# Both tiles' transposes in one burst ahead of the scores, the ninth key block spilled into a bank of scores

## The chip, the cores and the metric

One core of a Trainium2 chip. The time is the device time of one launch in microseconds (us); lower is better.

## The reference

One transformer layer on x of shape (4, 1024, 128), in float32. The change touches the attention alone.

```
x = x + attention(layernorm(x))          # 16 heads of 64, causal
    s = (q * scale) @ k.T                # per batch and head, 1024 x 1024
    p = where(j > i, 0, exp(s - max_j s))    # the maximum is over all keys, masked ones too
    out = (p @ v) / (sum_j p + 1e-8);  y = out @ Wo + bo
x = x + moe(layernorm(x))                # 8 experts, 4 of them picked by groups, and a shared one
```

## The kernel before

**Tiling.** Two heads of one batch form a pair (64 partitions each); there are PAIRS = 32 pairs. Queries stand in tiles of 128 rows, eight to a head. A *block* treats two query tiles of one head: a long one (slot 0) and a short one (slot 1), which by causality need 9 key blocks of 128 keys together (0 and 7, 3 and 4, 1 and 6, 2 and 5: `GROUPS`, each for both heads, so two blocks to a group). A pair is BLOCKS = 8 blocks, numbered on through all pairs (256).

**The steps of a block.** TensorE computes scores of a tile against all 1024 keys into two banks, `s_ps[slot]` (six matmuls a tile, two row halves of the array at a time, since float32 numbers are split into a high and a low part). DVE takes the row maximum over all 1024 columns (`row_max`, L726), and adds the mask on the diagonal block (`mask`, L732). ACT takes exp of only the key blocks that the tile needs, into `probs`, with the row's sum (`exps`, L507, an ACTIVATE and a read of its sum). DVE adds an epsilon (`denominators`, L737) and inverts (`invert`, L743), POOL multiplies `probs` by the inverse (`scale`, L424). Two blocks later TensorE transposes each key block as two halves of 64 rows (`transposes`, L1022) into `turned`, two banks that hold eight key blocks, ACT copies it to `probsT` (`take_T`, L516), and TensorE multiplies by the values (`values`, L1047), a half of a group's products in each block.

**The order on TensorE**, written out in the loop at L1142: transposes of the short tile of block - 2, scores of the long tile, scores of the short tile, transposes of the long tile of block - 2, one *unit* (a fill of q, k or v of the next pair at L962 and L971, or a half of the output projection, L971), and half a group's `values` (L1047). Since `turned` holds one tile at a time, the long tile's transposes wait until the short tile's are copied, and the next block's the other way round.

**The order on ACT** (L578): the copy of the long tile's transposes, `exps` of both tiles, the copy of the short tile's transposes of block - 1, `take_unit` (the unit's copy out of its bank), and in two blocks of eight `take_heads` (L530). **On DVE** (L837): first row maximum, denominators, mask, inverse of the block before, second row maximum, mask, and then additions, statistics and routing where a table puts them.

**Who waits for whom on TensorE:** `scores_of` (L989) waits for the exponential that last read its slot (`exp_done`); `transposes` for POOL's scaling (`scaled`) and ACT's copies (`t_taken`).

Of the kernel before, what the change touches and what calls it, by code (L numbers as in the profile page):

```python
# [11 lines left out]
P = 128  # L12
BANK = 512
# [8 lines left out]
BLOCKS = STEPS // 2  # L22

FIRST_T, SECOND_T = 1, 0
P_SLOTS = 6
# [49 lines left out]
def build(nc, x, Wq, Wkv, Wo, bo, gate_wT, bias, Wg, Wu, Wd, Wg_s, Wu_s, Wd_s, out):  # L75
    B, N, D = x.shape
    INNER = Wq.shape[1]
    DH = 64
# [22 lines left out]
    with ctx:  # L101
# [103 lines left out]
        m_ps = pb("m_ps", [P, BANK])  # L205

        down_ps = [o_ps, m_ps]

# [189 lines left out]
        def _(pool):  # L398
# [64 lines left out]

            for all_turned in t_ready:
                pool.wait_ge(all_turned, PAIRS * BLOCKS)
            for g in range(GROUPS_F):
# [9 lines left out]
        def _(sc):  # L476
# [26 lines left out]
            def exps(block, k):  # L503
                s, t = 2 * block + k, tile_of(block, k)
                at_least(sc, t_ready[k], block - P_SLOTS // 2 + 1)
# [5 lines left out]
            def take_T(block, k):  # L511
                group, t = block // 2, tile_of(block, k)
                row = GROUPS[group % 4][0] + 1 if k == 0 else 0
                at_least(sc, pv_done, group - 1)
                sc.wait_ge(t_ready[k], block + 1)
                nc.scalar.copy(  # L516
                    probsT[group % 2][:, row:row + t + 1, block % 2, :].rearrange("p j (r q) -> p r j q", r=2),
                    turned[:, :, 0:(t + 1) * DH].rearrange("p r (j q) -> p r j q", q=DH)).then_inc(t_taken[k], 1)

# [49 lines left out]
            def take_extra(n, e):  # L569
# [5 lines left out]
                else:  # L575
                    take_weights(i, m_ps[0:E * TB, 0:P])

            for n in range(PAIRS):  # L578
                for e in range(BLOCKS):
                    block = n * BLOCKS + e  # L580
                    if (n, e) in EXTRAS:
                        take_extra(n, e)
                    if block >= 2:
                        take_T(block - 2, SECOND_T)
                    exps(block, 0)
                    exps(block, 1)
                    if block >= 1:
                        take_T(block - 1, FIRST_T)
                    take_unit(n, e)
                    if n == PAIRS - 1 and e in HIGH_T:  # L590
                        take_high(HIGH_T.index(e))
                    if e == 7:
                        take_heads(n, 0)
                    elif n > 0 and e == 3:
                        take_heads(n - 1, 1)
# [12 lines left out]
            take_T(end - 2, SECOND_T)  # L608
            take_T(end - 1, FIRST_T)
            take_T(end - 1, SECOND_T)  # L610

# [43 lines left out]
        def _(dve):  # L655
# [181 lines left out]
            for n in range(PAIRS):  # L837
                for e in range(BLOCKS):
                    block = n * BLOCKS + e
                    if n == 0:  # L840
                        for b, c, _ in LATER_X.get(e, ()):
                            normalise(b, c)
                    row_max(block, 0)
                    if block > 0:
                        denominators(block - 1)
                    mask(block, 0)
                    if block > 0:
                        invert(block - 1)
                    row_max(block, 1)
# [35 lines left out]
            add(PAIRS - 1, 0)  # L885
            for all_turned in t_ready:
                dve.wait_ge(all_turned, PAIRS * BLOCKS)
            nc.vector.memset(probs[2][I:P, :], 0.0).then_inc(f_padded, 1)
# [48 lines left out]
        def _(pe):  # L937
# [71 lines left out]
            def transposes(block, k):  # L1009
                slot = (2 * block + k) % P_SLOTS  # L1010
                pe.wait_ge(scaled[k], block + 1)
                if block == 0:
                    pe.wait_ge(v_taken, 2)
                if k == FIRST_T:
                    at_least(pe, t_taken[SECOND_T], block)
                else:
                    pe.wait_ge(t_taken[FIRST_T], block + 1)
                for j in range(tile_of(block, k) + 1):
                    for r in range(2):

                        rows = slice(r * DH, (r + 1) * DH)
                        last = nc.tensor.transpose(turned[:, r, j * DH:(j + 1) * DH],  # L1022
                                                   probs[slot][rows, tile_cols(j)], ident[rows, rows])
                last.then_inc(t_ready[k], 1)

            def values(group, second):
# [4 lines left out]
                if not second:  # L1031
                    for taken in t_taken:
                        pe.wait_ge(taken, 2 * group + 2)
# [161 lines left out]

            end = PAIRS * BLOCKS
            transposes(end - 2, FIRST_T)
            values(PAIRS * 4 - 2, False)
            transposes(end - 2, SECOND_T)
            pe.wait_ge(added, 2 * PAIRS - 2)  # L1200
            project(PAIRS - 1, 0)
            transposes(end - 1, FIRST_T)
            values(PAIRS * 4 - 2, True)
            transposes(end - 1, SECOND_T)
            pe.wait_ge(exp_done, PAIRS * STEPS - 1)
# [8 lines left out]

            for taken in t_taken:
                pe.wait_ge(taken, PAIRS * BLOCKS)
            for g in range(GROUPS_F):
# [42 lines left out]
```

## Time and profile before

| | |
|---|---|
| median of 3 runs | 1247.43 us (1244.0 to 1248.03) |
| the profiled execution | 1244.8 us, its span 1243.0 us |
| granted TensorE clock | 0.996 |
| busy: PE, PE weight loads | 1209.0 us (97%), 891.2 us (72%) |
| busy: DVE, ACT, POOL | 964.8 (78%), 883.6 (71%), 676.4 (54%) |

PE is TensorE's matmuls and PEld its weight loads, which overlap the matmuls before them. A matmul's record is longer than the step to the next matmul, as they are pipelined; so the distance between two starts is the better measure of a step.

### The profile page before, as it was taken

The page shows a single profiled execution, that of the slowest core. Times are in us where ns is not written, and L with a number is a line of the kernel's source. Part 1 is how long each engine was busy: PE and PEld are TensorE (multiplying, and loading weights), DVE is VectorE, ACT ScalarE, POOL GpSimd, SP SyncE. Part 2 cuts the span into 40 slices and gives each one's busy share as a digit, 9 for nine tenths or more (in the row PEclk, how much of TensorE's full clock was granted, in tenths as well). Part 3 has the DMA queues.
Part 4 walks back from the last instruction along what each step waited for, and adds up shares of the span by engine and source line. Part 5 has one row for each costly group of instructions (what it writes and reads, how often), then busy time and mean ns, then how long its engine had stood idle before and what let it go on. Part 6 is the DMA issues. An engine that isn't in the chain of part 4 may idle for free.

```text
span 1243.0 us, 36053 instructions
## 1 busy us (share of the span) xinstructions
PE 1209.0 (97%) x14376; PEld 891.2 (72%) x14376; DVE 964.8 (78%) x1951; ACT 883.6 (71%) x1885; POOL 676.4 (54%) x814
## 2 busy tenths in 40 slices
PE   6899999999999999999999999999999999998998
PEld 3677777777777777777777777677767777765887
DVE  8877777777777777777878778887877787776885
ACT  4777777777777777777787767777777777785221
POOL 2665555555555656555555446555554565553463
PEclk9999999999999999999999999999999999999999
DMA  5222121211222222212120222121202222122231
GB/s 150 52 52 53 45 52 44 52 36 36 53 53 52 53 52 53 53 44 50 47 51 22 50 52 52 45 53 45 52 20 53 53 52 52 44 62 69 77 105 58
DMA packets 39157, 66.84 MB, mean 54 GB/s; under 512 B 8080, under 2 KB 18640, under 8 KB 38992
## 3 DMA queue, kind: packets, MB, share of 16 engines
q1 hardware_dynamic: 34768, 62.45, 20.2%
q8 instruction: 115, 1.88, 0.6%
q10 hardware_dynamic: 4224, 2.10, 0.6%
q14 instruction: 50, 0.41, 0.1%
HBM read 13.54 MB, written 2.23 MB: 13 GB/s over the span
## 4 chain that ended last, share of the span: by engine, by line
PE 88%; DVE 8%; ACT 2%; issue 1%; POOL 1%; DMA 0%; DVEq 0%; ACTq 0%
PE s_ps L1006 30%; PE o_ps L1047 19%; PE turned L1022 14%; PE m_ps L971 10%; PE m_ps L962 10%; DVE neg_max L726 2%; ACT probs L507 1%; PE m_ps L1192 1%; PE s_ps L1164 1%; PE o_ps L1192 1%; PE s_ps L1166 1%; PE s_ps L1165 1%; DVE heads L895 1%; DVE s_ps L732 1%; DVE probs L900 0%
## 5 line engine op out<-in xcount | busy, mean ns | idle before, releaser
L726 DVE TENSOR_REDUCE neg_max<-s_ps 128x1 f32<-128x1024 f32 x512 | 621.2, 1213 | 227.2 <-PE s_ps L1006 226.7
L424 POOL TENSOR_SCALAR probs<-probs,rden 128x128 f32<-128x128 f32 (+7 forms) x512 | 376.4, 749 | 472.6 <-DVE rden L743 472.6
L516 ACT COPY probsT<-turned 128x128 f32<-128x128 f32 (+7 forms) x512 | 325.6, 636 | 198.3 <-PE turned L1022 196.4
L507 ACT ACTIVATE probs<-s_ps,neg_max 128x1024 f32<-128x1024 f32 (+7 forms) x512 | 380.4, 744 | 51.9 <-DVE s_ps L732 30.8
L1047 PE MATMUL o_ps<-probsT,v 128*64 128x128 f32 (+1 forms) x3456 | 294.8, 309 | 1.5 <-ACT heads L530 1.5
L1022 PEld LDWEIGHTS turned<-ident,probs 64*128 64x128 f32 x4608 | 203.6, 138 | 109.1 <-issue 69.8
L1047 PEld LDWEIGHTS o_ps<-probsT,v 128*64 128x64 f32 x3456 | 212.8, 137 | 95.2 <-issue 71.8
L1022 PE MATMUL turned<-ident,probs 64*128 64x64 f32 x4608 | 240.1, 228 | 3.4 <-POOL probs L424 3.3
L1006 PE MATMUL s_ps<-k_high,q_high 64*128 64x512 f32 x512 | 232.9, 455 | 5.3 <-ACT probs L507 5.0
L1006 PE MATMUL s_ps<-k_high_swap,q_high_swap 64*128 64x512 f32 x512 | 233.2, 455 | 3.3 <-ACT probs L507 3.0
L1006 PE MATMUL s_ps<-k_low_swap,q_high_swap 64*128 64x512 f32 x512 | 201.4, 393 | 0.0
L1006 PE MATMUL s_ps<-k_low,q_high 64*128 64x512 f32 x512 | 201.3, 393 | 0.0
L1006 PE MATMUL s_ps<-k_high,q_low 64*128 64x512 f32 x512 | 200.8, 392 | 0.0
L1006 PE MATMUL s_ps<-k_high_swap,q_low_swap 64*128 64x512 f32 x512 | 200.3, 391 | 0.0
L732 DVE TENSOR_TENSOR s_ps<-s_ps,later 128x128 f32<-128x128 f32 x512 | 153.1, 299 | 8.8
L962 PE MATMUL m_ps<-xT,wqk 128*64 128x512 f32 x496 | 134.3, 620 | 0.2 <-ACT xT L544 0.2
L1006 PEld LDWEIGHTS s_ps<-k_high,q_high 64*128 64x128 f32 x512 | 97.6, 191 | 38.4 <-ACT probs L507 31.3
L1006 PEld LDWEIGHTS s_ps<-k_high_swap,q_high_swap 64*128 64x128 f32 x512 | 97.6, 191 | 17.6 <-ACT probs L507 11.6
L1006 PEld LDWEIGHTS s_ps<-k_low_swap,q_high_swap 64*128 64x128 f32 x512 | 94.7, 185 | 11.3
L1006 PEld LDWEIGHTS s_ps<-k_low,q_high 64*128 64x128 f32 x512 | 94.8, 185 | 9.9
L507 ACT ACTIVATION_READ_ACCUMULATOR probs<-s_ps,neg_max 128x1 f32 x512 | 101.1, 197 | 0.0
L1006 PEld LDWEIGHTS s_ps<-k_high_swap,q_low_swap 64*128 64x128 f32 x512 | 95.9, 187 | 3.5
(177 smaller groups left out, 1439.1 us busy)
## 6 DMA issues: line engine op xcount, KB each, us to landing
q_high_swap<-q_high SPq DMA_DIRECT2D x62, 256.0 KB, 3.5
q_low_swap<-q_low SPq DMA_DIRECT2D x62, 256.0 KB, 4.7
k_high_swap<-k_high SPq DMA_DIRECT2D x62, 128.0 KB, 2.2
k_low_swap<-k_low SPq DMA_DIRECT2D x62, 128.0 KB, 2.4
expert_w<-weight_rows SPq DMA_DIRECT2D x32, 128.0 KB, 3.0
probsT<-weight_rows SPq DMA_DIRECT2D x32, 128.0 KB, 3.0
out<-wqk ACTq DMA_DIRECT2D x8, 256.0 KB, 2.3
stream<-in_L_attn_x SPq DMA_DIRECT2D x3, 512.0 KB, 5.8
```

What stands on the lines that cost most here:

```text
L424: nc.gpsimd.tensor_scalar(pr[:, 0:(t + 1) * P], pr[:, 0:(t + 1) * P], rden[:, s % STEPS:s % STEPS + 1], 1.0, ALU.mult, ALU.mult).then_inc( ...
L507: nc.scalar.activation(probs[s % P_SLOTS][:, 0:(t + 1) * P], s_ps[k][:, 0:(t + 1) * P], ACT.Exp, bias=neg_max[:, s % STEPS:s % STEPS + 1], ...
L516: nc.scalar.copy(probsT[group % 2][:, row:row + t + 1, block % 2, :].rearrange("p j (r q) -> p r j q", r=2), turned[:, :, 0:(t + 1) * DH]. ...
L726: nc.vector.tensor_reduce(neg_max[:, s % STEPS:s % STEPS + 1], s_ps[k][:], AX.X, ALU.max, negate=True)\
L732: nc.vector.tensor_tensor(diagonal, diagonal, later[:], ALU.add).then_inc(max_ready, 1)
L895: nc.vector.tensor_tensor(some, s_ps[k][0:rows, 0:HALF], some, ALU.mult).then_inc(f_silu, 1)
L962: last = nc.tensor.matmul(m_ps[rows, :], w[:, cols], xT[:, first:first + HALF], start=True, stop=True)
L971: last = nc.tensor.matmul(bank[rows, tile_cols(j)], four[:, j * P + a * DH:j * P + (a + 1) * DH], by, start=True, stop=True)
L1006: last = nc.tensor.matmul(s_ps[slot][:, half(c)], qs, ks, start=(k == 0), stop=(k == 2))
L1022: last = nc.tensor.transpose(turned[:, r, j * DH:(j + 1) * DH], probs[slot][rows, tile_cols(j)], ident[rows, rows])
L1047: last = nc.tensor.matmul(o_ps[h * DH:(h + 1) * DH, :].rearrange("p (t q) -> p t q", q=P)[:, places, :], v[n % 2][:, j, h * DH:(h + 1) * D ...
L1192: last = nc.tensor.matmul(bank[:, tile_cols(j)], actT[g % 2][c][:, tile_cols(j)], wd[:, c, :], start=(c == 0), stop=(c == CHUNKS - 1))
```

## The change

TensorE transposes both tiles of block - 2 at the start of a block, ahead of both scores. The long tile comes first. Eight key blocks fill `turned`; the ninth, the last of the long tile, goes to `spill`, the first 128 columns of the short tile's second bank of scores, which only the row maximum reads, as the short tile has at most four key blocks. Both halves of the ninth block go into that one bank. Its half of rows 64 to 127 is written in the middle of the burst, after a wait for both row maxima of the previous block, and its other half near the end, after a wait of TensorE for the first half (`spilled_half`). ACT copies the spill first (`take_spill`), and the eight key blocks in one copy after the previous block's unit and heads (`behind`). The short tile's scores wait for the spill's copy. DVE computes the denominators and inverses ahead of the first row maximum. `values` waits for both copies.

```diff
@@ psum and semaphores
+        spill = s_ps[SHORT][:, BANK:BANK + P]
...
-        t_ready = [sem("t_ready_long"), sem("t_ready_short")]
-        t_taken = [sem("t_taken_long"), sem("t_taken_short")]
+        t_ready = sem("t_ready")
+        t_taken = sem("t_taken")
+        spilled_half = sem("spilled_half")
+        spill_taken = sem("spill_taken")
@@ POOL
-                    for k in (FIRST_T, SECOND_T):
+                    for k in (LONG, SHORT):
                         scale(n * BLOCKS + e, k)
@@ ACT
+            def take_spill(block):
+                group = block // 2
                 at_least(sc, pv_done, group - 1)
+                sc.wait_ge(t_ready, block + 1)
+                nc.scalar.copy(probsT[group % 2][:, TB, block % 2, :], spill).then_inc(spill_taken, 1)
...
+                    if block >= 2:
+                        take_spill(block - 2)
+                    if block >= 1:
+                        behind(*divmod(block - 1, BLOCKS))
+                    if block >= 2:
+                        take_T(block - 2)
                     if (n, e) in EXTRAS:
                         take_extra(n, e)
-                    if block >= 2:
-                        take_T(block - 2, SECOND_T)
                     exps(block, 0)
                     exps(block, 1)
-                    if block >= 1:
-                        take_T(block - 1, FIRST_T)
-                    take_unit(n, e)
@@ DVE
-                    row_max(block, 0)
                     if block > 0:
                         denominators(block - 1)
+                        invert(block - 1)
+                    row_max(block, 0)
                     mask(block, 0)
-                    if block > 0:
-                        invert(block - 1)
@@ TensorE, scores_of
                 at_least(pe, exp_done, s - 1)
+                if slot == SHORT:
+                    at_least(pe, spill_taken, block - 1)
@@ TensorE, transposes
+                at_least(pe, t_taken, block)
+                at_least(pe, spill_taken, block)
+                long, short = tile_of(block, LONG), tile_of(block, SHORT)
+                places = [(LONG, j, turned, (short + 1 + j) * DH) for j in range(long)]
+                places += [(SHORT, j, turned, j * DH) for j in range(short + 1)]
...
+                pe.wait_ge(scaled[LONG], block + 1)
+                spilled = (LONG, long, spill, 0)
+                for i, place in enumerate(places):
+                    if i == long:
+                        pe.wait_ge(scaled[SHORT], block + 1)
+                    turn_half(*place, 0)
+                    if i == 4:
+                        pe.wait_ge(row_read, 2 * min(block + 2, PAIRS * BLOCKS))
+                        turn_half(*spilled, 1).then_inc(spilled_half, 1)
+                    if i > 4:
+                        turn_half(*places[i - 1], 1)
+                    if i < 4:
+                        turn_half(*place, 1)
+                pe.wait_ge(spilled_half, block + 1)
+                turn_half(*spilled, 0)
+                turn_half(*places[-1], 1).then_inc(t_ready, 1)
@@ TensorE, the loop
                     if block >= 2:
-                        transposes(block - 2, FIRST_T)
+                        transposes(block - 2)
                     scores_of(block, 0)
...
-                    if block >= 2:
-                        transposes(block - 2, SECOND_T)
                     unit(n, e)
```

At the end of the attention, the last two blocks' transposes, values and projections are reordered in the same sense.

## Rows read from the trace of the kernel before

**Rows 1.** The page: chain by line; a costly group (busy, mean ns, idle before).

```profile
PE 88%; DVE 8%; ACT 2%; issue 1%; POOL 1%; DMA 0%; DVEq 0%; ACTq 0%
PE s_ps L1006 30%; PE o_ps L1047 19%; PE turned L1022 14%; PE m_ps L971 10%; PE m_ps L962 10%; DVE neg_max L726 2%; ACT probs L507 1%; PE m_ps L1192 1%; PE s_ps L1164 1%; PE o_ps L1192 1%; PE s_ps L1166 1%; PE s_ps L1165 1%; DVE heads L895 1%; DVE s_ps L732 1%; DVE probs L900 0%
...
L1022 PE MATMUL turned<-ident,probs 64*128 64x64 f32 x4608 | 240.1, 228 | 3.4 <-POOL probs L424 3.3
```

**Rows 2.** Windows: four successive pairs, 430.30 to 565.34; one, then their sum (clock behind POOL's).

```profile
430.30:464.01 33.71, 33.71 (x435) 24.72 (x431) 25.50 (x51) 25.91 (x56) 19.27 (x25) 1.00 0.20 48
...
sum 135.04, PE 134.97 PEld 99.00 DVE 102.01 ACT 103.60 POOL 77.07; mean PE 33.74 PEld 24.75 DVE 25.50 ACT 25.90 POOL 19.27
```

**Rows 3.** Order of time, PE, block 105 (start, duration, engine, line, names).

```profile
466.05 0.65 PE L962 MATMUL m_ps<-xT,wqk 128*64 128x512 f32 x2
...
468.15 0.40 PE L1022 MATMUL turned<-ident,probs 64*128 64x64 f32 x6
...
468.36 0.47 PE L1006 MATMUL s_ps<-k_high_swap,q_high_swap 64*128 64x512 f32 x1
...
469.12 0.39 PE L1006 MATMUL s_ps<-k_high_swap,q_high_swap 64*128 64x512 f32 x1
...
469.61 0.39 PE L1006 MATMUL s_ps<-k_low,q_high 64*128 64x512 f32 x1
469.82 0.54 PE L1022 MATMUL turned<-ident,probs 64*128 64x64 f32 x12
...
470.29 1.08 PE L962 MATMUL m_ps<-xT,wqk 128*64 128x512 f32 x4
...
472.17 0.28 PE L1022 MATMUL turned<-ident,probs 64*128 64x64 f32 x2
```

**Rows 4.** Order of time, DVE, POOL and ACT, block 105.

```profile
469.34 1.23 DVE L726 TENSOR_REDUCE neg_max<-s_ps 128x1 f32<-128x1024 f32 x1 [1.26 <-PE s_ps L1006]
...
470.81 0.15 DVE L743 RECIPROCAL rden<-den 128x2 f32<-128x2 f32 x1
470.88 1.20 DVE L726 TENSOR_REDUCE neg_max<-s_ps 128x1 f32<-128x1024 f32 x1
471.06 1.47 POOL L424 TENSOR_SCALAR probs<-probs,rden 128x128 f32<-128x128 f32 x2 [2.87 <-DVE rden L743]
...
472.12 0.30 DVE L732 TENSOR_TENSOR s_ps<-s_ps,later 128x128 f32<-128x128 f32 x1
...
472.51 0.37 ACT L507 ACTIVATE probs<-s_ps,neg_max 128x128 f32<-128x128 f32 x1
...
472.77 0.19 ACT L507 ACTIVATION_READ_ACCUMULATOR probs<-s_ps,neg_max 128x1 f32 x1
472.87 0.25 ACT L516 COPY probsT<-turned 128x128 f32<-128x128 f32 x1
```

**Rows 5.** Order of time, two waits of TensorE's scores for ACT.

```profile
472.16 0.20 ACT L507 ACTIVATION_READ_ACCUMULATOR probs<-s_ps,neg_max 128x1 f32 x1
...
472.41 0.50 PE L1006 MATMUL s_ps<-k_high,q_high 64*128 64x512 f32 x1
...
490.02 0.18 PEld L1006 LDWEIGHTS s_ps<-k_high,q_high 64*128 64x128 f32 x1 [0.35 <-ACT probs L507]
```

**Rows 6.** Order of time, PE, block 1, where no transposes follow the scores.

```profile
27.07 0.39 PE L1006 MATMUL s_ps<-k_low,q_high 64*128 64x512 f32 x1
27.39 1.08 PE L962 MATMUL m_ps<-xT,wqk 128*64 128x512 f32 x4
```

**Rows 7.** Groups by shape on ACT (busy, mean ns, idle before).

```profile
L516 ACT COPY probsT<-turned 128x1024 f32<-128x1024 f32 x64 | 64.8, 1013 | 73.2 <-PE turned L1022 73.0
...
L507 ACT ACTIVATE probs<-s_ps,neg_max 128x512 f32<-128x512 f32 x64 | 44.1, 689 | 7.7 <-DVE s_ps L732 2.4 <-PE turned L1022 0.6
```

**Rows 8.** Order of time, PE, first scores of the last pair's last two blocks.

```profile
1117.86 0.50 PE L1006 MATMUL s_ps<-k_high,q_high 64*128 64x512 f32 x1 [0.49 <-ACT probs L507]
...
1121.90 0.50 PE L1006 MATMUL s_ps<-k_high_swap,q_high_swap 64*128 64x512 f32 x1 [0.43 <-ACT probs L507]
```

More of the change, by code:

```diff
@@ L22 @@
 BLOCKS = STEPS // 2
-FIRST_T, SECOND_T = 1, 0
+LONG, SHORT = 0, 1
 P_SLOTS = 6
@@ L461, in weigh @@
                                         ALU.mult).then_inc(f_weighed, 1)
-            for all_turned in t_ready:
-                pool.wait_ge(all_turned, PAIRS * BLOCKS)
+            pool.wait_ge(t_ready, PAIRS * BLOCKS)
             for g in range(GROUPS_F):
@@ L504, in exps @@
                 s, t = 2 * block + k, tile_of(block, k)
-                at_least(sc, t_ready[k], block - P_SLOTS // 2 + 1)
+                at_least(sc, t_ready, block - P_SLOTS // 2 + 1)
                 sc.wait_ge(max_ready, s + 1)
@@ L509, in exps, with take_T @@
                                      accum_out=exp_sum[:, s % STEPS:s % STEPS + 1]).then_inc(exp_done, 1)
-            def take_T(block, k):
-                group, t = block // 2, tile_of(block, k)
-                row = GROUPS[group % 4][0] + 1 if k == 0 else 0
+            def take_spill(block):
+                group = block // 2
                 at_least(sc, pv_done, group - 1)
-                sc.wait_ge(t_ready[k], block + 1)
+                sc.wait_ge(t_ready, block + 1)
+                nc.scalar.copy(probsT[group % 2][:, TB, block % 2, :], spill).then_inc(spill_taken, 1)
+            def take_T(block):
                 nc.scalar.copy(
-                    probsT[group % 2][:, row:row + t + 1, block % 2, :].rearrange("p j (r q) -> p r j q", r=2),
-                    turned[:, :, 0:(t + 1) * DH].rearrange("p r (j q) -> p r j q", q=DH)).then_inc(t_taken[k], 1)
+                    probsT[block // 2 % 2][:, 0:TB, block % 2, :].rearrange("p j (r q) -> p r j q", r=2),
+                    turned[:].rearrange("p r (j q) -> p r j q", q=DH)).then_inc(t_taken, 1)
             def take_wide(m, what, c):
@@ L576, in take_extra, with behind @@
                     take_weights(i, m_ps[0:E * TB, 0:P])
+            def behind(n, e):
+                take_unit(n, e)
+                if e == 7:
+                    take_heads(n, 0)
+                elif n > 0 and e == 3:
+                    take_heads(n - 1, 1)
             for n in range(PAIRS):
@@ L580, in _ @@
                     block = n * BLOCKS + e
+                    if block >= 2:
[4 more added lines that the diff above has]
+                        take_T(block - 2)
                     if (n, e) in EXTRAS:
                         take_extra(n, e)
-                    if block >= 2:
-                        take_T(block - 2, SECOND_T)
                     exps(block, 0)
                     exps(block, 1)
-                    if block >= 1:
-                        take_T(block - 1, FIRST_T)
-                    take_unit(n, e)
                     if n == PAIRS - 1 and e in HIGH_T:
                         take_high(HIGH_T.index(e))
[L592 to L595, printed above, removed]
                     if (n, e) == (18, 2):
@@ L607, in _ @@
             end = PAIRS * BLOCKS
-            take_T(end - 2, SECOND_T)
-            take_T(end - 1, FIRST_T)
-            take_T(end - 1, SECOND_T)
+            take_spill(end - 2)
+            behind(PAIRS - 1, BLOCKS - 1)
+            take_T(end - 2)
+            take_spill(end - 1)
+            take_T(end - 1)
             def sigmoid(g, c):
@@ L885, in _ @@
             add(PAIRS - 1, 0)
-            for all_turned in t_ready:
-                dve.wait_ge(all_turned, PAIRS * BLOCKS)
+            dve.wait_ge(t_ready, PAIRS * BLOCKS)
             nc.vector.memset(probs[2][I:P, :], 0.0).then_inc(f_padded, 1)
@@ L1007, in scores_of, with transposes, turn_half @@
                 last.then_inc(s_ready, 1)
-            def transposes(block, k):
-                slot = (2 * block + k) % P_SLOTS
-                pe.wait_ge(scaled[k], block + 1)
+            def transposes(block):
                 if block == 0:
                     pe.wait_ge(v_taken, 2)
[L1014 to L1024, printed above, removed]
+                at_least(pe, t_taken, block)
[3 more added lines that the diff above has]
+                places += [(SHORT, j, turned, j * DH) for j in range(short + 1)]
+                def turn_half(k, j, into, at, r):
+                    rows, cols = slice(r * DH, (r + 1) * DH), tile_cols(j)
+                    into = into[:, r, at:at + DH] if into is turned else into[:, r * DH:(r + 1) * DH]
+                    return nc.tensor.transpose(into, probs[(2 * block + k) % P_SLOTS][rows, cols], ident[rows, rows])
+                pe.wait_ge(scaled[LONG], block + 1)
[14 more added lines that the diff above has]
+                turn_half(*places[-1], 1).then_inc(t_ready, 1)
             def values(group, second):
@@ L1031, in values @@
                 if not second:
-                    for taken in t_taken:
+                    for taken in (t_taken, spill_taken):
                         pe.wait_ge(taken, 2 * group + 2)
@@ L1196, in _ @@
             end = PAIRS * BLOCKS
-            transposes(end - 2, FIRST_T)
+            transposes(end - 2)
             values(PAIRS * 4 - 2, False)
-            transposes(end - 2, SECOND_T)
+            values(PAIRS * 4 - 2, True)
             pe.wait_ge(added, 2 * PAIRS - 2)
             project(PAIRS - 1, 0)
-            transposes(end - 1, FIRST_T)
-            values(PAIRS * 4 - 2, True)
-            transposes(end - 1, SECOND_T)
+            transposes(end - 1)
             pe.wait_ge(exp_done, PAIRS * STEPS - 1)
@@ L1213, in _ @@
             project(PAIRS - 1, 1)
-            for taken in t_taken:
-                pe.wait_ge(taken, PAIRS * BLOCKS)
+            pe.wait_ge(t_taken, PAIRS * BLOCKS)
             for g in range(GROUPS_F):
```

## The prediction

> **What bounds the kernel now.** I read the summary first: TensorE carries 88% of the chain that ended last, most of it in scores (L1006), value products (L1047), transposes (L1022) and the two kinds of fill [rows 1]. Then four pairs of heads by windows: 135.04 us for four, so 33.76 us a pair and 4.22 a block, with TensorE busy throughout at full clock, and DVE, ACT and POOL at 25.5, 25.9 and 19.3 of the 33.7 [rows 2]. A busy record of TensorE hides small stalls, because a matmul's record runs on past its successor's start. So I took the order of time of one block and measured from start to start [rows 3], and then the chain that leads from its scores through DVE and ACT to the exponentials [rows 4]. TensorE sets the pace; the others run one block behind it with little to spare.
>
> In block 105 (the second of a pair), six transposes start at 468.15, scores at 468.36, the short tile's scores at 469.12, the last scores at 469.61, twelve transposes at 469.82, the fill at 470.29 and the next block's transposes at 472.17 [rows 3]. The mode change in front of the fill and the one in front of the transposes are in these gaps.
>
> **What there is to win.** Two waits of TensorE show. At 472.41 the scores of the next block start 0.24 after its two transposes, where two transposes need about 0.09 (a late first step, 0.05, one 0.03): the exponential's read of its sum ran 472.16 to 472.36, and the loads follow 0.05 later. And at 490.02 the short tile's scores sat 0.35 behind ACT's exponential [rows 5].
>
> **The sum, TensorE alone.** A transpose pair costs 0.062: twelve span 0.54, less one's 0.228 [rows 1, 3], over five steps. Eighteen in a burst take eight steps, 0.05 for the first after a mode change, and 0.03 to the scores: 0.58. First to last scores is 1.25 [rows 3]. From scores straight to a fill, with no transposes between, took 0.32 (27.07 to 27.39) [rows 6]. From unit to the next transposes is 1.88 here and 2.10 in the block before (466.05 to 468.15, a half of the value products with wider moving tiles) [rows 3]. So a block needs 4.03 or 4.25, and a pair 33.12: 0.64 below today's 33.76. Merging the bursts saves nothing of itself: before, scores to transposes to fill costs 0.21 + 0.47, of which five steps are 0.31, so 0.37 against 0.32 plus one more step of 0.06. The 0.64 is the stalls, and all of it could come back only if no wait replaced them.
>
> **What the change adds.**
>
> (a) *The spilled halves.* Both halves of the ninth key block land in one bank, so the second waits on TensorE itself for the first. The first is in the fifth pair, the second in the ninth, four steps or 0.25 later. A transpose lasts 0.228, and a release reaches a load 0.05 after the end [rows 1, 5], so 0.28: late by 0.03. Its load can then not run ahead, and the step behind it costs 0.11, not 0.06 (as after the mode change: six transposes 0.40, not 0.54 - 3 x 0.06 = 0.35) [rows 3]. I take 0.085 a block, 0.68 a pair. No row has TensorE waiting for itself. Below, the bound is nothing (released before the queue is there); above, a release as slow as ACT's (0.09) and a load wholly exposed (0.14): 0.23 + 0.09 + 0.14 - 0.25, about 0.2.
>
> The Trainium skill (TensorE: Matmul & The Clock Gate, "The cost: per-tile semaphore tail") gives 26.3 ns for each further increment by a matmul. Were that the whole price, an estimate by that page, (a) would be 0.21 a pair and the sum some 15 us lower. No row shows it.
>
> (b) *The row maximum in front of the spill.* The fifth pair also waits for the last reader of the short tile's second bank, the previous block's second row maximum. The maximum starts 0.98 after the scores (469.34 less 468.36), the second 1.47 behind it (today 1.54, with an inverse between that moves out), and takes 1.20 [rows 4]. With scores at 0.665 after the block's first transpose, it ends at 4.32 and is seen at 4.37. After a short block (4.03 + 0.085 = 4.12) the fifth pair would run at 4.37: no more than the load's lead, 0.05, is lost, in four blocks, 0.2 a pair. After a long block it is hidden by 0.2.
>
> (c) *The short tile's scores wait for ACT's copy of the spill.* This copy stands behind the previous block's short exponential. From scores: 0.98 to the maximum, 1.47, 1.24, the mask 0.30, 0.09, and the exponential with its sum 0.46 for one key block (472.51 to 472.96) or 0.78 for four (0.69, and 0.09) [rows 4, 7]: 4.54 to 4.86. The copy starts 0.10 before that end (472.87 against 472.96), takes 0.26, and is seen 0.05 later [rows 4, 5]: 0.21 more. In the block after a short one this is 1.30, 1.62, 1.41, 1.51 after its first transpose for short tiles of 1, 4, 2 and 3 key blocks; its short scores are due at 0.665 + 0.76 = 1.43, 0.05 later with (b), and a load that starts at its matmul costs 0.10 more. Lost: 0, 0.24, 0.06, 0.13, together about 0.45 a pair. Bounds: nothing if the pieces overlap better, 0.9 if long blocks are hit too.
>
> (d) *Denominators and inverse in front of the first row maximum.* With the short exponential done at up to 4.86 + 0.665 - 4.12 = 1.41, two small instructions of 0.15, like the inverse's row, end at 1.7; the maximum is due at 0.665 + 0.98 = 1.65. Nothing, or 0.05 once a pair. The inverse comes over a microsecond earlier, and POOL's scaling (1.47 for both tiles [rows 4]) ends at about 3.2, long before both tiles are wanted at 4.1. If that cover went, up to the 0.37 of the first tile would be TensorE's.
>
> (e) *ACT.* The same 1152 columns a block in two copies, 0.26 and 1.01 [rows 4, 7], instead of two others. Unit, copies and long exponential stand in a new order; I put unit and heads at 0.5 each, as half-size neighbours of the 1.01 copy; after a short exponential at 1.4, spill, unit, heads and the wide copy end at about 3.5, when the long mask ends at 3.2. The long exponential (0.37 for one key block and 0.69 for four, so 0.107 for each and 1.12 for eight, and 0.09 [rows 4, 7]) is done at 4.4 undelayed, and the next long scores are due at 4.12 + 0.665 = 4.78: 0.3 of cover, which is just enough; gone, each 0.1 costs 0.1 in two blocks of a pair. SP and POOL issue what they issued; POOL's splits start no later than now.
>
> **Sum.** 33.12 + 0.68 + 0.2 + 0.45 = 34.45 a pair, 0.69 above 33.76. Over the 31 pairs that have fills, 21.4 us. I let the pairs with routing work on DVE count the same: their extra waits are hidden, but the inverse then adds to DVE. The last pair has no fills, and its blocks are short (4.04 from 1117.86 to 1121.90, with ACT awaited) [rows 8]; there (b) sets 0.98 + 1.47 + 1.20 + 0.05 + 0.33 + 0.085 + 0.05 = 4.17 at least: 2 us. 1244.8 + 23 = **1268 us**. The profiled execution lies 2.6 below the median of the three runs shown, so this is 1.6% to 1.9% slower. A difference of 0.3% (3.7 us) is about what can be told from none.
>
> **Rivals.**
>
> 1. *The stalls go and nothing takes their place.* The new waits are met in time and (a) costs nothing: 33.12 to 33.2 a pair, 31 x 0.6 = 18 us less, **1227**. For it: every other engine has 8 us of 34 to spare [rows 2]. Against: the chain to the short exponential is a sum of fixed pieces, and even its own end, without the copy, is past the load's lead in half the blocks. It decides if (a) to (c) together cost below 0.5 a pair.
>
> The Trainium skill (TensorEngine Tiling (Array Packing), "Key Properties") has changing the tiling mode drain TensorE. If going between transposes and scores were such a change, one a block would vanish, at the drain of 0.1 that value products to transposes shows, and 25 us be won. The rows speak against it: after scores the first transpose starts at 0.21, an ordinary step, while a fill after scores starts at 0.32 [rows 3, 6]; so the number of changes stays two.
>
> 2. *They cancel.* (a) is near nothing, (b) and (c) stay: 33.8 a pair, **1247**. For it: (a) is the term with no row of its own, and is all of the difference to this case.
>
> 3. *The self-wait is dearer.* (a) at 0.2 or more, which also delays the scores behind which DVE's maximum, and so (b) and (c), stand: another 0.115 x 248 = 28 us less what it hides of (c), **1288**. Against: a release of 0.05 is what ACT's waiters show.
>
> **Chances and range.** Forecast 0.57, rival 1 0.16, rival 2 0.13, rival 3 0.14. The likeliest case's own range, with (a) from 0.05 to 0.13 and (c) from 0.2 to 0.7, is 1255 to 1280. To leave out no more than 2 in 10 it reaches to rival 2 and to the edge of rival 3: 1240 to 1286. Faster by over 0.3%: rival 1 and a little of rival 2, 0.19. Within: 0.1. Slower: 0.71.
>
> **What the profile after would show.** (a): in each burst a gap of some 0.08 before the last two transposes, and the burst at 0.66 from its first start to the scores. (b): TensorE waiting on DVE's row maximum inside bursts of every second block, under 0.1 each. (c): scores of the short tile waiting for ACT's small copy, 0.1 to 0.25, worst in the fifth block of a pair. Waits of the long tile's scores for an exponential gone. POOL's inverse reached 1.3 us earlier. Pairs at 34.4. Wrong would be: bursts with no gap and pairs at 33.2, or a wait of the long scores for an exponential that ACT's new order delays.

## The result, and the profile after

The changed kernel takes 1274.2 us (median of four runs, 1273.87 to 1276.27) against 1245.91 for the kernel before. The ratio is 1.0231, with a 95% interval of 1.0212 to 1.025: 2.3% slower. The forecast was 1268, slower. The profiled execution took 1276.27 us, with a span of 1274.5, 31.5 more than before.

The same view of windows as in [rows 2], four successive pairs of heads of the changed kernel: the first pair's window, then the sum.

```profile
442.19:477.13 34.94, 34.90 (x432) 24.11 (x431) 27.34 (x51) 26.06 (x57) 19.19 (x24) 1.00 0.20 47
...
sum 139.42, PE 139.33 PEld 96.38 DVE 109.40 ACT 104.29 POOL 76.72; mean PE 34.83 PEld 24.10 DVE 27.35 ACT 26.07 POOL 19.18
```

A pair takes 139.42 / 4 = 34.86 us instead of 33.76 [rows 2], at the same granted clock of 1.00. ACT and POOL are busy as long as before. DVE shows 27.35 a pair where it showed 25.50, with the same instructions: its two small ones no longer overlap the end of a row maximum. That alone costs nothing: a kernel below with the same order, `den_first_again`, is busy for as long on DVE and is the fastest.

A block looks like this on TensorE; it is block 105, as in [rows 3], and the lines are from the order of time. `s_ps<-ident,probs` are the two spilled halves.

```profile
481.01 0.52 PE L1035 MATMUL turned<-ident,probs 64*128 64x64 f32 x9
...
481.31 0.22 PE L1035 MATMUL s_ps<-ident,probs 64*128 64x64 f32 x1
...
481.37 0.35 PE L1035 MATMUL turned<-ident,probs 64*128 64x64 f32 x6
...
481.60 0.27 PE L1035 MATMUL s_ps<-ident,probs 64*128 64x64 f32 x1
...
481.69 0.48 PE L1018 MATMUL s_ps<-k_high_swap,q_high_swap 64*128 64x512 f32 x1
...
482.96 0.39 PE L1018 MATMUL s_ps<-k_low,q_high 64*128 64x512 f32 x1
...
483.28 1.08 PE L972 MATMUL m_ps<-xT,wqk 128*64 128x512 f32 x4
...
485.16 0.52 PE L1035 MATMUL turned<-ident,probs 64*128 64x64 f32 x9
```

The burst takes 0.68 from its first start to the scores (481.01 to 481.69), the scores 1.27, the way from scores to the fill 0.32, and from the fill to the next burst 1.88. The forecast had 0.665, 1.25, 0.32 and 1.88. Each spilled half is one record; the second starts 0.29 after the first.

The fifth block of the same pair, block 108, order of time, shows what a slow one adds: ACT's read of the short exponential's sum, its copy of the spill, and the scores of the short tile behind it. The last bracket is the idle time of the weight loads and the engine that ended it.

```profile
494.44 0.47 PE L1018 MATMUL s_ps<-k_high,q_high 64*128 64x512 f32 x1
...
494.89 0.19 ACT L511 ACTIVATION_READ_ACCUMULATOR probs<-s_ps,neg_max 128x1 f32 x1
494.98 0.26 ACT L519 COPY probsT<-s_ps 128x128 f32<-128x128 f32 x1
...
495.11 0.17 DVE L749 TENSOR_SCALAR den<-exp_sum 128x2 f32<-128x2 f32 x1 [0.90 <-ACT probs L511]
...
495.35 0.18 PEld L1018 LDWEIGHTS s_ps<-k_high,q_high 64*128 64x128 f32 x1 [0.41 <-ACT probs L511]
495.38 0.47 PE L1018 MATMUL s_ps<-k_high,q_high 64*128 64x512 f32 x1
495.43 1.22 DVE L738 TENSOR_REDUCE neg_max<-s_ps 128x1 f32<-128x1024 f32 x1
```

The short tile's scores start 0.94 after the long tile's, where 0.76 is the undisturbed distance [rows 3]. The bracket names the exponential (L511), but its read of the sum had ended at 495.08; the load waited for the copy, which ended at 495.24. In the sixteen plain pairs (blocks 8 to 135, before statistics and routing begin) the first load of the short tile's scores starts 0.11 after the end of this copy in every one of the 128 blocks. DVE, for its part, starts the row maximum at 495.43, 0.99 after the scores, as always: the denominators in front of it were through in time.

The list of waits says where the engines' slack went (engine, line, who ended the wait, us in total, times, longest).

```profile
ACT probs L511 <- DVE s_ps L744: 249.2, 467, 1.8
DVE den L749 <- ACT probs L511: 121.3, 223, 1.6
```

ACT waits more for DVE than before, where the first of these lines had 30.8 us in 86 waits; these waits alone do not set the pace. What TensorE lost is in short stalls, most of them under 0.3, that a busy record covers. So the stretches were compared by windows, cut at the first scores of blocks 8, 136, 200, 248 and 255 in either kernel. First the kernel before, then the changed one.

```profile
59.29:599.05 539.76, 539.62 (x6848) 395.86 (x6849) 407.47 (x800) 415.07 (x897) 310.84 (x386) 1.00 0.20 49
599.05:881.10 282.05, 279.92 (x3480) 204.14 (x3477) 231.03 (x483) 213.20 (x459) 155.83 (x193) 0.99 0.19 47
881.10:1092.82 211.72, 208.58 (x2599) 152.26 (x2596) 167.82 (x346) 159.77 (x343) 117.09 (x145) 0.99 0.21 50
1092.82:1121.90 29.08, 25.97 (x330) 18.91 (x326) 23.93 (x48) 23.66 (x52) 15.21 (x19) 1.00 0.10 29
1121.90:1243.01 121.11, 109.34 (x755) 92.46 (x755) 84.14 (x144) 38.01 (x66) 51.21 (x41) 1.00 0.27 79
```

```profile
59.72:616.35 556.63, 556.26 (x6853) 385.53 (x6852) 437.06 (x800) 417.40 (x898) 309.32 (x385) 1.00 0.20 47
616.35:909.26 292.91, 287.37 (x3479) 200.26 (x3477) 241.14 (x483) 214.27 (x460) 153.48 (x192) 0.99 0.19 45
909.26:1124.29 215.03, 211.92 (x2597) 147.52 (x2596) 176.31 (x346) 160.51 (x344) 115.15 (x144) 1.00 0.22 52
1124.29:1154.93 30.64, 27.67 (x330) 18.97 (x330) 25.45 (x48) 23.57 (x53) 15.22 (x18) 1.00 0.04 11
1154.93:1274.46 119.53, 108.37 (x744) 92.03 (x743) 84.27 (x143) 37.86 (x66) 50.97 (x40) 1.00 0.27 80
```

Sixteen plain pairs lost 16.9 us (1.05 each), the next eight, with statistics and routing on DVE, 10.9 (1.36 each), the six after them 3.3, and the last pair's seven blocks 1.6. The first eight blocks lost 0.4, and the end of the kernel gave 1.6 back.

Part of the difference between these stretches is the clock. For some 3.4 us at a time it was granted at its lower level (0.50, 1.2 GHz): once in the eight pairs and once in the next six before the change, and twice in the eight and never in the six after it. First the kernel before, then the changed one.

```profile
712.00:715.30 3.30, 3.30 (x20) 1.91 (x18) 0.35 (x1) 2.04 (x6) 1.54 (x2) 0.50 0.00 0
927.00:930.30 3.30, 3.30 (x32) 2.61 (x30) 2.33 (x5) 0.70 (x2) 0.62 (x2) 0.50 0.00 0
```

```profile
733.40:736.70 3.30, 3.30 (x34) 2.12 (x30) 0.34 (x2) 0.67 (x4) 1.46 (x2) 0.50 0.00 0
760.70:764.00 3.30, 3.30 (x26) 2.32 (x22) 0.74 (x4) 1.04 (x4) 1.46 (x2) 0.50 0.02 5
```

At half the clock such a stretch can cost up to half of its length, 1.7 us (an estimate). So the eight pairs lost between 9.2 and 10.9 to the change itself, and the six between 3.3 and 5.0.

### The profile page after: what moved, and what is told of

The parts are those of the page before. It is cut to its first block, busy times and chain, and to the rows that moved or that the text cites. A ratio compares the mean times of both kernels' runs of the same rounds, so it can differ in the third digit from the quotient of the medians.

```text
span 1274.5 us, 35797 instructions
## 1 busy us (share of the span) xinstructions
PE 1238.7 (97%) x14376; PEld 872.2 (68%) x14376; DVE 1015.0 (80%) x1951; ACT 887.6 (70%) x1885; POOL 670.3 (53%) x814
## 3 DMA queue, kind: packets, MB, share of 16 engines
q8 instruction: 115, 1.88, 0.6%
## 4 chain that ended last, share of the span: by engine, by line
PE 88%; DVE 9%; ACT 2%; issue 1%; DMA 0%; DVEq 0%; ACTq 0%
PE s_ps L1018 29%; PE o_ps L1076 19%; PE turned L1035 12%; PE m_ps L981 10%; PE m_ps L972 9%; DVE neg_max L738 3%; PE s_ps L1035 3%; PE m_ps L1219 1%; PE s_ps L1191 1%; PE o_ps L1219 1%; PE s_ps L1193 1%; PE s_ps L1192 1%; DVE s_ps L744 1%; DVE heads L700 1%; DVE heads L905 1%
## 5 line engine op out<-in xcount | busy, mean ns | idle before, releaser
L429 POOL TENSOR_SCALAR probs<-probs,rden 128x1024 f32<-128x1024 f32 (+7 forms) x512 | 375.5, 746 | 507.5 <-DVE rden L755 507.5
L511 ACT ACTIVATE probs<-s_ps,neg_max 128x1024 f32<-128x1024 f32 (+7 forms) x512 | 379.2, 741 | 249.8 <-DVE s_ps L744 249.2
L522 ACT COPY probsT<-turned 128x1024 f32<-128x1024 f32 x256 | 263.5, 1029 | 0.0
L1018 PE MATMUL s_ps<-k_high_swap,q_high_swap 64*128 64x512 f32 x512 | 235.8, 461 | 5.8 <-ACT probsT L519 3.7
L1035 PEld LDWEIGHTS turned<-ident,probs 64*128 64x128 f32 x4096 | 183.5, 138 | 71.8 <-issue 71.3
L1035 PE MATMUL turned<-ident,probs 64*128 64x64 f32 x4096 | 223.9, 232 | 0.3 <-POOL probs L429 0.3
L744 DVE TENSOR_TENSOR s_ps<-s_ps,later 128x128 f32<-128x128 f32 x512 | 153.1, 299 | 17.6
L749 DVE TENSOR_SCALAR den<-exp_sum 128x2 f32<-128x2 f32 x256 | 44.8, 175 | 122.7 <-ACT probs L511 121.3
L1018 PEld LDWEIGHTS s_ps<-k_high,q_high 64*128 64x128 f32 x512 | 106.6, 208 | 39.1 <-ACT probs L511 31.3
L1035 PE MATMUL s_ps<-ident,probs 64*128 64x64 f32 x512 | 127.5, 249 | 2.3 <-DVE neg_max L738 2.3
L1018 PEld LDWEIGHTS s_ps<-k_high_swap,q_high_swap 64*128 64x128 f32 x512 | 106.5, 208 | 31.4 <-issue 22.3
```

The costliest lines, as they stand in the source:

```text
L429: nc.gpsimd.tensor_scalar(pr[:, 0:(t + 1) * P], pr[:, 0:(t + 1) * P], rden[:, s % STEPS:s % STEPS + 1], 1.0, ALU.mult, ALU.mult).then_inc( ...
L522: nc.scalar.copy(probsT[block // 2 % 2][:, 0:TB, block % 2, :].rearrange("p j (r q) -> p r j q", r=2), turned[:].rearrange("p r (j q) -> p ...
L744: nc.vector.tensor_tensor(diagonal, diagonal, later[:], ALU.add).then_inc(max_ready, 1)
L749: nc.vector.tensor_scalar(den[:, 2 * e:2 * e + 2], exp_sum[:, 2 * e:2 * e + 2], DEN_EPS, None, ALU.add).then_inc(den_summed, 1)
L1035: return nc.tensor.transpose(into, probs[(2 * block + k) % P_SLOTS][rows, cols], ident[rows, rows])
```

## The experiments

The theory after the result: the slowdown is TensorE's wait for its own first half, and the short tile's scores behind ACT's small copy; the early inverse is what lets the burst start on time. Rivals: DVE's new order is the bound, or the burst itself is dear. Each ratio is to the kernel before, timed on the same chip.

**The three waits taken away, one after the other.** `scores_free`:

```diff
-                spilled = (LONG, long, spill, 0)
+                spilled = (LONG, long, turned, places[0][3])
...
-                if slot == SHORT:
-                    at_least(pe, spill_taken, block - 1)
```

> The changed kernel with both halves of the ninth key block written over the first place of the other bank pair, ACT's small copy reading from there, and the short tile's scores no longer waiting for that copy; the self-wait and the row-maximum wait stay. (The ninth block's probabilities are replaced by others, so the output is another.) Theory (self-wait, and short scores behind ACT's small copy): the pair falls from 34.78 by 0.6, 18 us less, about 1256. Rival that DVE's new order is the cause: 1274 as now. Rival that the burst itself is dear: 1274, within 3.

Measured: 1254.27, ratio to the kernel before 1.0063 (1.0048 to 1.0078). That is 20 us less than the change, where 18 was expected. A pair takes 34.10, from a window of its trace:

```profile
434.11:468.21 34.10, 34.10 (x432) 24.28 (x431) 27.34 (x51) 25.91 (x57) 19.23 (x24) 1.00 0.20 48
```

`burst_alone` leaves out `wait_ge(row_read, ...)` and `wait_ge(spilled_half, ...)` too:

> As scores_free, and in addition neither the wait for the row maximum nor TensorE's wait for its own first half: one burst of eighteen transposes, nothing else. (The ninth block's probabilities are replaced.) Theory: with all three waits gone the pair is at 33.5, 38 us less than now, about 1236 and 10 below the kernel before. Rival that the burst itself is dear: above 1246. Rival DVE order: 1265 or more.

Measured: 1237.38, 0.9923 (0.9908 to 0.9938). All three waits together are 37 us. The burst itself is not dear, and DVE's order, which this kernel has, is not the cause.

`no_self_wait` takes away the self-wait alone:

```diff
-                pe.wait_ge(spilled_half, block + 1)
-                turn_half(*spilled, 0)
+                turn_half(LONG, long, turned, places[0][3], 0)
```

> The changed kernel with the second spilled half written over the first place, so that TensorE's wait for its own first half can go; all else stays. (Half of the ninth block's probabilities are replaced.) Theory: the burst to scores shrinks from 0.67 to 0.58, 0.68 a pair, of which the short scores' wait takes back 0.3: 12 us less, about 1262. If the self-wait costs nothing: 1274. If it is the whole loss: 1246.

Measured: 1261.92, 1.0125 (1.0109 to 1.0142): 12 us less than the change, as expected. Alone it is worth less than the gap it closes: in the sixteen plain pairs the bursts are 0.75 a pair shorter than in the change, and the scores 0.38 longer, because the short ones wait longer for the copy.

`half_at_7th` makes the suspected wait later instead (`i == 4`, `i > 4`, `i < 4` become 6):

> The changed kernel with the first spilled half in the seventh pair of the burst instead of the fifth, two steps ahead of the second one instead of four. Theory: the self-wait is late by 0.28 - 0.125 and costs 0.20 a block instead of 0.085; part of it is hidden by the short scores' wait: 21 us more, about 1295. If the self-wait costs nothing: 1274, or less by the row-maximum wait.

Measured: 1294.08, 1.0376 (1.036 to 1.0392), 20 us more. The two halves in its trace, order of time:

```profile
501.42 0.22 PE L1035 MATMUL s_ps<-ident,probs 64*128 64x64 f32 x1
501.48 0.23 PE L1035 MATMUL turned<-ident,probs 64*128 64x64 f32 x2
501.71 0.27 PE L1035 MATMUL s_ps<-ident,probs 64*128 64x64 f32 x1
```

They stand 0.29 apart with one pair of transposes between them, exactly as with three pairs between them in the change. So 0.29 is the time of the wait itself, and the pairs that stand in it are hidden.

**Placements and orders.** `half_at_4th` gives the wait more to hide behind (`i == 3` and so on):

> The changed kernel with the first spilled half in the fourth pair, five steps ahead of the second. Theory: the self-wait is met in time and costs 0.03 or less, but the row-maximum wait comes 0.06 earlier and is exposed in the blocks that follow short ones, by up to 0.1 in four blocks: between 6 us less and 3 more, about 1272.

Measured: 1267.84, 1.0185 (1.0164 to 1.0206), about 6 us better than the change and at the good end of what was expected. Its halves stand 0.31 apart in most bursts, which is the length of five steps, so the self-wait is nearly met: a burst takes 0.61 to the scores, against 0.67 in the change and 0.58 without the wait. In three blocks of a pair it takes 0.66 to 0.68, as the row-maximum wait, one step earlier here, now shows.

`dve_spill` moves the small copy to DVE:

```diff
 (DVE)
+                    if block >= 2:
+                        take_spill(block - 2)      # nc.vector.tensor_copy(..., spill)
                     if block > 0:
                         denominators(block - 1)
                         invert(block - 1)
```

> The changed kernel with the copy of the spill done by DVE, ahead of its denominators, instead of by ACT behind the short exponential. Theory: the copy is done some 0.5 after the scores start whatever the exponential does; the short scores then wait for the exponential alone, and the pair falls by 0.4 to 0.6: 12 to 18 us less, about 1259. Rival that DVE is the bound since its new order: slower than now, as it gets 256 more instructions.

Measured: 1273.17, 1.023 (1.0213 to 1.0247). This missed: as good as no change. The theory's part of it holds where it was read: in the fifth block of a pair the short scores start 0.79 after the long ones instead of 0.94, and the four pairs take 137.70, so 34.43 each instead of 34.86. Order of time of that block, then the windows of the four pairs and of the eight with routing:

```profile
489.96 0.47 PE L1020 MATMUL s_ps<-k_high,q_high 64*128 64x512 f32 x1
...
490.26 0.29 DVE L742 COPY probsT<-s_ps 128x128 f32<-128x128 f32 x1 [0.49 <-PE turned L1037]
...
490.69 0.18 PEld L1020 LDWEIGHTS s_ps<-k_high,q_high 64*128 64x128 f32 x1 [0.23 <-ACT probs L511]
490.70 0.18 PEld L1020 LDWEIGHTS s_ps<-k_high_swap,q_high_swap 64*128 64x128 f32 x1
490.75 0.44 PE L1020 MATMUL s_ps<-k_high,q_high 64*128 64x512 f32 x1
```

```profile
438.35:576.05 137.70, 137.70 (x1716) 96.27 (x1715) 116.04 (x233) 97.67 (x193) 76.67 (x96) 1.00 0.20 48
...
610.50:902.28 291.78, 285.33 (x3478) 198.54 (x3477) 256.07 (x547) 201.52 (x396) 153.38 (x192) 1.00 0.19 45
```

But the eight pairs with routing take 291.8, as good as the change's 292.9, although the clock was at its lower level twice there in the change's trace and never in this one; and the six after them take 36.15 each against 35.84. In the eight DVE is busy 256 of 292 us, 15 more than in the change. That DVE is the bound there fits, as its rival said, but no run took it apart. The profiled span, 1269.0, is 5.5 below the change's, of which the two stretches at the lower clock can be up to 3.4 (an estimate); the timed runs show no difference. The expectation had counted all pairs alike.

`after_den_late` puts DVE's order of before into the changed kernel:

> The changed kernel with DVE's order of before: denominators and inverse behind the first row maximum. Theory: no difference, 1274 within 4, as the maximum starts 0.98 to 1.00 after the scores in either. Rival that the order is the cause: 1250.

Measured: 1336.73, 1.0741 (1.0725 to 1.0757), 62 us more than the change. The expectation looked only at when the row maximum starts, and forgot who waits for the inverse. Order of time on POOL and TensorE:

```profile
500.25 1.46 POOL L429 TENSOR_SCALAR probs<-probs,rden 128x768 f32<-128x768 f32 x2 [3.06 <-DVE rden L755]
```

```profile
501.30 0.49 PE L1036 MATMUL turned<-ident,probs 64*128 64x64 f32 x9 [0.21 <-POOL probs L429]
501.60 0.22 PE L1036 MATMUL s_ps<-ident,probs 64*128 64x64 f32 x1
501.77 0.40 PE L1036 MATMUL turned<-ident,probs 64*128 64x64 f32 x6
```

POOL's scaling ends at 501.71, and the burst, which wants the long tile 0.21 before it is there and then the short one, which comes at 501.71, holds the next scores twice. In the kernel before, the long tile's transposes stood behind both scores and could wait for it for nothing.

`before_den_first` is that half of the change alone, in the kernel before:

```diff
-                    row_max(block, 0)
                     if block > 0:
                         denominators(block - 1)
+                        invert(block - 1)
+                    row_max(block, 0)
                     mask(block, 0)
-                    if block > 0:
-                        invert(block - 1)
```

> The kernel before with only DVE's order changed: denominators and inverse ahead of the first row maximum. Theory: the order costs at most 0.1 in the blocks with late short exponentials (0.7 to 0.8 after the scores start, 0.3 for the two instructions, the maximum due at 0.98): nothing to 5 us more, 1246 to 1251. Rival that this order is the cause of the slowdown: 1265 or more.

Measured: 1238.49, 0.9951 (0.9935 to 0.9968): faster than the kernel before, where nothing to 5 us more was expected. This missed too.

**The gain, and whose it is.** Three kernels, side by side.

> The same kernel as before_den_first, timed closer and beside the burst without its waits. If the early denominators and inverse are a gain of their own, the ratio to the kernel before is again 0.995; if the first figure was the chip's, 1.000.

Measured: 1236.23, 0.9925 (0.9909 to 0.994). This version beats both kernels, by 0.75% and by 3%. A part of the 0.75% goes with the granted clock. On this chip the kernel before had a mean clock of 0.993 to 0.997 in its eleven executions, and those at 0.993 took 1246.9 to 1247.5 us, those at 0.997 1242.1 and 1244.5; this version had 0.997 or more in all five. Beside the two at 0.997 the gain is 6 to 8 us. In before_den_first, with 0.996 in all its executions and in most of the kernel before's, it was 6.

> The same kernel as burst_alone, on the same chip as den_first_again. Both have the early inverse; the one adds the burst and the new order of ACT without any of the three waits. If the burst gives what the forecast's sum without waits said (33.12 against 33.76 a pair, less the short scores' wait for the exponential, 33.4 to 33.5), it lies 2 to 5 us below den_first_again; if the burst gives nothing, they are equal; if the 10 us were all the burst's, it lies 10 below.

Measured: 1236.63, 0.9932 (0.9917 to 0.9947). Equal to den_first_again, so the burst without its waits gives nothing that can be timed. The windows of the sixteen plain pairs in each, den_first_again first:

```profile
59.28:596.03 536.75, 536.69 (x6849) 395.46 (x6850) 434.13 (x800) 414.92 (x898) 309.11 (x385) 1.00 0.20 49
```

```profile
58.74:595.13 536.39, 536.31 (x6853) 373.50 (x6850) 434.41 (x801) 414.06 (x897) 308.92 (x385) 1.00 0.21 49
```

That is 33.55 and 33.52 a pair, where the kernel before has 33.74 (539.76 for the sixteen). Of 0.21 a pair that the burst without waits gains, 0.19 are the early inverse's and 0.02 the burst's. The rest of the forecast's 0.64 of stalls did not go away; it moved. In burst_alone_again the fifth block's short scores wait for the exponential instead:

```profile
477.81 0.48 PE L1016 MATMUL s_ps<-k_high,q_high 64*128 64x512 f32 x1
...
478.47 0.19 ACT L511 ACTIVATION_READ_ACCUMULATOR probs<-s_ps,neg_max 128x1 f32 x1
...
478.71 0.18 PEld L1016 LDWEIGHTS s_ps<-k_high,q_high 64*128 64x128 f32 x1 [0.40 <-ACT probs L511]
```

The exponential's sum is read until 478.66, and the load follows at 478.71, 0.90 after the long scores.

> As burst_alone, but with the wait for the row maximum in the fifth pair kept (the ninth block's probabilities are replaced). Theory: the fifth pair is due 0.25 after the first transpose, the maximum is seen between 0.2 and 0.35 in blocks that follow short ones: up to 0.1 in four blocks of a pair, 3 us more than burst_alone, within 2. If the wait costs nothing: equal.

Measured: 1239.12, 0.9943 (0.9926 to 0.996), 2.5 us above burst_alone_again. It is the size expected, but the intervals overlap, and with their ends taken together up to some 5 us would fit. The traces say less: the sixteen plain pairs take 33.54 each against 33.52, which is under 1 us for the whole kernel. Whether the row-maximum wait costs anything by itself stays open.

## Why the prediction was right, and where a term was off

From start to start in the order of time, as means over the sixteen plain pairs, a pair divides like this. (The forecast's 0.68 and 0.2 stand with the bursts, its 0.45 with the scores. The windows above are cut at scores and give 34.79 and 33.52 for the last two.)

| us a pair | forecast | the change | burst_alone_again |
|---|---|---|---|
| first transpose to first scores | 5.52 | 5.42 | 4.67 |
| first scores to last scores | 10.45 | 10.85 | 10.33 |
| last scores to unit | 2.56 | 2.57 | 2.57 |
| unit to next transposes | 15.92 | 15.96 | 15.96 |
| together | 34.45 | 34.80 | 33.53 |

**TensorE alone: right.** Burst, scores, fill and products, where nothing holds them, took the times of the sum, and the number of mode changes stayed two: 0.32 from scores to the fill, none between transposes and scores. What was said to be won, 0.64 a pair, was counted as stalls that go if nothing replaces them; with all three waits gone only 0.21 came. The short exponential's end is itself too late for the load of the short scores, which should run some 0.05 ahead of its matmul, in the first and the fifth block of a pair, where the scores take 0.12 and 0.22 longer than 1.25. The sum stands as a floor that no kernel here reached (33.12; the best 33.52).

**(a) The self-wait: right.** 0.29 apart against the 0.28 forecast, in all but a few of the 128 bursts of the plain pairs; a burst takes 0.67 with it and 0.58 without it, so 0.09 a block where 0.085 was forecast. The three runs that remove it, expose it more or nearly hide it moved by 12 less, 20 more and 6 less. The other end, an increment's 26.3 ns by the Trainium skill (TensorE: Matmul & The Clock Gate, "The cost: per-tile semaphore tail"), would be 6.5 us over 248 blocks (an estimate); no_self_wait gave 12 with part of it taken back by the short scores. Here the price was the round trip and not the increment.

**(b) The row maximum: too dear.** 0.2 a pair was forecast. In the change the bursts of a plain pair take 0.67 to 0.68 from the first start to the scores, but for the first block's 0.70; so 0.03 a pair is the most that can be this wait's. That the blocks which it should have hit had been lengthened by (c) fits this, but is not shown. Alone it shows 0.02 a pair, and 2.5 us in the timed runs that are not clear of noise (row_wait_only).

**(c) The short scores behind ACT's copy: the right wait, mis-sized.** The forecast said 0.45 a pair. The scores of a plain pair take 10.85 in place of 8 x 1.25, so 0.85 was lost there, and taking the wait away won 20 us, 34.86 - 34.10 = 0.76 a pair. This is the term of the sum that was mis-sized. Over 31 pairs its 0.4 would be 12 us, more than the 6 between forecast and result; (b), the last six pairs with fills and the end of the kernel gave some of it back, so the total is closer than its largest term. Its failed piece is "is seen 0.05 later": this was read from the exponential's read of its sum, and a copy is seen 0.11 after its end (495.24 to 495.35), in all 128 blocks. The blocks behind short ones lost 0.22, 0.05, 0.28 and 0.12 (first, third, fifth, seventh of a pair) where 0.13, 0, 0.24 and 0.06 were forecast, and the four others, forecast at nothing, 0.19 together. So its other end, 0.9 "if long blocks are hit too", was the nearer one. That the 0.06 of a later release is the whole of the missing 0.4 is not shown; it is of that size.

**(d) The early inverse: right on the place, not on its worth.** The row maximum was not delayed. That the scaling is finished "long before both tiles are wanted" is the cover that after_den_late took away, at 62 us / 248 = 0.25 a block, within the "up to 0.37" given for it. What was not seen is that the order is worth 6 to 8 us of its own. The likely way, read from the traces and not taken apart: the second row maximum follows the first by 1.46 instead of 1.54 [rows 4] (481.04 less 479.58 below, order of time on DVE in den_first_again), the short exponential ends 0.07 earlier, and the scores that wait for it start earlier.

```profile
479.28 0.17 DVE L737 TENSOR_SCALAR den<-exp_sum 128x2 f32<-128x2 f32 x1 [0.91 <-ACT probs L507]
479.48 0.17 DVE L743 RECIPROCAL rden<-den 128x2 f32<-128x2 f32 x1
479.58 1.23 DVE L726 TENSOR_REDUCE neg_max<-s_ps 128x1 f32<-128x1024 f32 x1
480.83 0.30 DVE L732 TENSOR_TENSOR s_ps<-s_ps,later 128x128 f32<-128x128 f32 x1
481.04 1.21 DVE L726 TENSOR_REDUCE neg_max<-s_ps 128x1 f32<-128x1024 f32 x1
```

**(e) ACT: right.** Its long exponential started when DVE's mask was done (L511 waits for L744; in block 105 ACT had stood idle for 0.68), not when ACT became free. The unit's and the heads' copies took 0.60 each (0.5 was put), and the cover held.

**The sum over the kernel.** 31 pairs at 0.69 gave 21; plain pairs lost 1.05, those with routing 1.36, and the six behind them 0.55. That the pairs with routing lost more than plain ones looks like a second miss ("I let the pairs with routing count the same"), but it lies in two of the eight: counted from 0, pair 19 (blocks 152 to 159) lost 1.8 and pair 20 (160 to 167) 3.9, the other six 5.2 together, or 0.9 each. Of pair 20's 3.9, 2.0 are in block 166, which takes 8.31 from its first transposes to the next ones in place of 6.28, and in which the clock was at its lower level from 760.7 to 764.0. So the one more stretch at the lower clock can be up to 1.7 of the 2.5 us above the plain rate; the cause of the rest stays open. The last pair's 2 us were 1.6. The 1.6 us at the end of the kernel, given back, were not foreseen.

**The rivals.** Rival 1's condition was not met: (a) to (c) cost 34.79 - 33.52 = 1.27 a pair and not under 0.5. With them gone the kernel is faster, but by 9 us and not 18, and most of that is the early inverse's. Rivals 2 and 3 were not the case, as the self-wait costs what was forecast, neither nothing nor 0.2 a block. That transposes to scores would be a mode change is refuted by the change's own rows: a burst gives way to scores after 0.09 with a late step, while scores to a fill takes 0.32.

## What to carry to other kernels

Moving work in front of the bound engine's next step moves its waits too: cost each release on the producer's kind of instruction, not on one row that happens to be at hand. A wait of an engine on its own pipelined work had a fixed round trip here, so count the independent steps between the two ends. And take a change apart before keeping or dropping it: the part of this one that was there to support the burst (the inverse ahead of the row maximum) was the only part that gained, 0.5 to 0.75% by itself.

## What the runs showed of the hardware

TensorE's wait for its own matmul, both in the array's 64-row mode at the full clock, took 0.29 us from the start of the one to the start of the other, whether one or three pairs of transposes stood between them; with four between them (0.31) all but 0.03 of its cost was hidden. A load was released 0.05 after ACT's read of an accumulated sum (478.66 to 478.71) and 0.11 after the end of its copy of 128 columns (128 blocks of 128 in the change). TensorE's clock was granted at 0.50 for stretches of some 3.4 us, and not at the same places in two executions of one kernel: before_den_first's trace has three of them ahead of the end of the kernel, den_first_again's one. DVE's two small instructions show 0.17 each when they stand alone, against 0.15 for the inverse between larger ones [rows 4].
